# Gelu in one ScalarE activation, with the mask rows and the ranks in another order

**Profiler page.** One profiled execution on the slowest core, in us unless ns is written; L12 is line 12 of the kernel. 1 busy time (PEld: TensorE's weight loads), 2 busy tenths in 40 slices (PEclk: granted clock), 3 DMA queues, 4 the chain that ended last, 5 costly groups with the idle time before them and its releaser, 6 DMA issues.

```text
span 223.5 us, 5332 instructions; the slowest of 8 cores (222.7 to 224.3 us)
## 1 busy us (share of the span) xinstructions
PE 207.4 (93%) x1813; PEld 121.4 (54%) x1836; DVE 169.9 (76%) x603; ACT 147.3 (66%) x353; POOL 79.6 (36%) x191
## 2 busy tenths in 40 slices
PE   6888998888989999999999999999999999899985
PEld 2558767655755444334533543454455566596762
DVE  6977695597699699998799778978661288778843
ACT  6697593238564775694598668859799844617931
POOL 4863751057595235104511321033244342035010
PEclk9999999999999999999999999999999999999999
DMA  4789999200453131030131000010000000000000
GB/s 111 207 272 252 168 166 171 50 0 25 144 175 117 43 108 41 16 110 3 54 102 61 3 4 0 4 55 1 6 2 4 3 0 0 3 0 3 3 0 23
DMA packets 9973, 14.01 MB, mean 63 GB/s; under 512 B 2153, under 2 KB 7914, under 8 KB 9690
## 3 DMA queue, kind: packets, MB, share of 16 engines
q1 hardware_dynamic: 9946, 13.68, 23.8%
HBM read 8.20 MB, written 1.70 MB: 44 GB/s over the span
## 4 chain that ended last, share of the span: by engine, by line
PE 38%; issue 8%; POOL 4%; ACT 4%; DVE 3%; POOLq 0%; DVEq 0%; ACTq 0%
PE psum L1251 25%; PE psum L1630 11%; ACT shared L1188 1%; POOL rstd L587 1%; POOL shared L687 1%; DVE parts_cmp L768 1%; PE psum L1647 1%; ACT xn L1029 1%; POOL shared L619 1%; ACT parts_cmp L1040 1%; ACT parts_cmp L1045 1%; POOL base L625 0%; DVE stats L993 0%; POOL parts_cmp L687 0%; DVE rope_c L971 0%
## 5 line engine op out<-in xcount | busy, mean ns | idle before, releaser
L954 DVE CUSTOM_DVE_ANT_0 hidden<-psum,diagmask 128x128 bf16<-128x128 f32 (+7 forms) x128 | 89.2, 754 | 14.3 <-PE psum L1251 8.8
L1188 ACT ACTIVATE shared<-psum 128x512 f32<-128x512 f32 x108 | 57.9, 614 | 8.4 <-PE psum L1251 6.9
L1251 PE MATMUL psum<-k,q 128*128 128x512 bf16 (+3 forms) x185 | 47.2, 326 | 2.0 <-issue 1.0
L1251 PE MATMUL psum<-q,k 128*128 128x512 bf16 (+3 forms) x182 | 44.9, 325 | 0.6 <-DMA q<-shift 0.5
L1251 PEld LDWEIGHTS psum<-q,k 128*128 128x128 bf16 x192 | 16.7, 97 | 22.1 <-ACT shared L1188 7.3
L1630 PE MATMUL psum<-shared,v 128*32 128x256 f32 (+1 forms) x480 | 28.4, 362 | 0.2 <-ACT rope_c L1211 0.2
L1251 PE MATMUL psum<-ones 128*128 128x512 bf16 x90 | 24.5, 398 | 2.3 <-DVE ones L896 2.1
L1251 PEld LDWEIGHTS psum<-k,q 128*128 128x128 bf16 x192 | 15.6, 97 | 18.5 <-DVE mx L954 7.1
L687 POOL TENSOR_SCALAR_AFFINE_SELECT shared<-shared 128x512 f32<-128x512 f32 x24 | 15.0, 637 | 29.4 <-ACT shared L1188 22.0
L1188 ACT ACTIVATE parts_cmp<-psum 128x512 f32<-128x512 f32 x36 | 19.7, 604 | 0.2
L1630 PEld LDWEIGHTS psum<-shared,v 128*32 128x32 f32 x480 | 13.2, 109 | 11.1 <-issue 3.5
(11 more groups left out here) (239 smaller groups left out, 361.9 us busy)
## 6 DMA issues: line engine op xcount, KB each, us to landing
k<-qk_parts SPq DMA_DIRECT2D x21, 96.0 KB
q<-qk_parts SPq DMA_DIRECT2D x21, 96.0 KB
q<-q_rest SPq DMA_DIRECT2D x1, 1792.0 KB
k<-k_rest SPq DMA_DIRECT2D x1, 1792.0 KB
qk_parts<-parts_cmp SPq DMA_DIRECT2D x12, 128.0 KB, 2.1
masks<-in_masks SPq DMA_DIRECT2D x1, 1024.0 KB, 8.4
rope_c<-in_rope SPq DMA_DIRECT2D x1, 1024.0 KB, 11.8
xa<-in_x SPq DMA_DIRECT2D x2, 256.0 KB, 3.2
```

The lines of the kernel that those rows point to most:

```text
L954: V.tensor_tensor_reduce(out=junk_v[:, x % 3, 0:n], in0=psum[:, first_bank:first_bank + (n + 511) // 512].rearrange("p a c -> p (a c)")[:, ...
L1188: A.activation(kept(e)[:, n * m:n * m + n, 0:512 // n], bank(BANK_OF["st", e, m][0]).rearrange("p (j q) -> p j q", j=n), ACT.Exp, scale=SC ...
L1251: return M.matmul(out, w, m, start=start, stop=stop)
```

**Timings so far.**

| | us |
|---|---|
| median of 3 runs (lowest, highest) | 227.26 (226.99, 227.66) |
| the profiled execution, its time | 226.24 |
| its span on the slowest core, core 7 (all: 222.7 to 224.3) | 224.3 |
| granted TensorE clock, all cores | 0.997 to 1.000 of full speed |
| TensorE matmuls busy | 207.4 |
| VectorE busy | 169.9 |
| ScalarE busy | 147.3 |

**Reference program.**

```python
x = x + 0.5 * ffn(layernorm(x)); x = x + attn(layernorm(x)); x = x + 0.5 * ffn(layernorm(x))

def ffn(x):
    weights = (x @ router_w)[..., 0] + router_b[0]
    topv, topi = top_k(weights, k=128)            # 0.125 * 1024
    thr = topv[:, -1]; sel_idx = sort(topi[:, :127])
    x_sel, w_sel = x[sel_idx], weights[sel_idx]
    m_sel = attention_mask[sel_idx][:, sel_idx]    # indices past the mask's 512 rows stop at its last
    hn = rmsnorm(x_sel, ln1)
    q, kk = rope(heads(hn @ wq), pos), rope(heads(hn @ wk), pos)
    o = softmax(q @ kk.T / sqrt(8) + m_sel) @ heads(hn @ wv) @ wo
    x1 = x_sel + o
    x2 = x1 + gelu_tanh(rmsnorm(x1, ln2) @ w1) @ w2
    out[sel_idx] = x2 * w_sel
    return out + x * (1 - (weights > thr))
```

**Change tried.**

- `tanh(u*(1+c*u*u))*...` in four steps over two engines becomes one activation `Gelu_apprx_tanh` for each half of the hidden row; the factor of the weight goes from 0.25 to 0.5 with it. A one-element activation of that function stands ahead, behind the copies of the slots; after the gelu of `ffn(0)` a one-element exp follows.
- The mask rows are summed in another order, in two banks, and copied in two halves; the first four heads' scores are made in two pairs, one ahead of the mask columns and one behind.
- In `ffn(1)` ScalarE does its comparisons after two of the last four normalised blocks; TensorE adds ScalarE's counts in another place, and the numbers of `keep_warm` change.

```diff
-WARM_RANKS = (2, 1, 1, 1, 4, 4, 3, 2)
+WARM_RANKS = (2, 1, 1, 1, 1, 1, 4, 3)
 
 HIDDEN = (0, 7)
 SCORES = (0, 1, 4, 5)
+SECOND_PAIR = 7
+ROW_BANKS = (5, 4)
...
-                    if h % HG == 0:
-                        ve.wait_ge(sc_ps, HG * f + h // HG + 1)
-                    V.tensor_tensor_reduce(out=sc[:, h, 0:KEEP], in0=bank(SCORES[h // HG], 128 * (h % HG), 128 * (h % HG) + KEEP),
+                    if h % HG == 0 or h == 2:
+                        ve.wait_ge(sc_ps, (G + 1) * f + h // HG + 1 + (h >= 2))
+                    at, to = (SECOND_PAIR, h - 2) if h in (2, 3) else (SCORES[h // HG], h % HG)
+                    V.tensor_tensor_reduce(out=sc[:, h, 0:KEEP], in0=bank(at, 128 * to, 128 * to + KEEP),
...
-                step(V.tensor_scalar(quarter_w[:], xs[:, AUX_W:AUX_W + 1], 0.25, None, ALU.mult))
+                step(V.tensor_scalar(half_w[:], xs[:, AUX_W:AUX_W + 1], 0.5, None, ALU.mult))
...
                 V.tensor_tensor(hn[:], bank(TURNED[4], 0, 128), x1t[:], ALU.mult).then_inc(hn_ready, 1)
-                for n in range(2):
-
-                    us = slice(F // 2 * n, F // 2 * n + F // 2)
-                    ve.wait_ge(usq_ready, 2 * f + n + 1)
-                    V.scalar_tensor_tensor(usq[:, us], usq[:, us], 1.0, bank(HIDDEN[n], 0, F // 2), ALU.add, ALU.mult).then_inc(arg_ready, 1)
-                for n in range(2):
-                    us = slice(F // 2 * n, F // 2 * n + F // 2)
-                    ve.wait_ge(tanh_ready, 2 * f + n + 1)
-                    V.scalar_tensor_tensor(gel[:, us], th[:, us], 1.0, bank(HIDDEN[n], 0, F // 2), ALU.add, ALU.mult).then_inc(gel_ready, 1)
-
                 ve.wait_ge(x2_ps, f + 1)
-                V.scalar_tensor_tensor(proc[:, 0:cols], bank(1, 0, cols), quarter_w[:, 0:1], x1w[:, 0:cols],
+                V.scalar_tensor_tensor(proc[:, 0:cols], bank(1, 0, cols), half_w[:, 0:1], x1w[:, 0:cols],
...
                     h = 1 - n
                     ac.wait_ge(nmr_ready, NORM_AT[norm_of[f]] + n + 1)
-                    normalised_tokens(range(HB * h, HB * h + HB), xn_ready, xa)
-                later_weights(f)
+                    if f == 1 and n == 1:
+                        normalised_tokens(range(2), xn_ready, xa)
+                        later_weights(f)
+                        normalised_tokens(range(2, HB), xn_ready, xa)
+                    else:
+                        normalised_tokens(range(HB * h, HB * h + HB), xn_ready, xa)
+                if f == 0:
+                    later_weights(f)
...
+                def rows_copied(n):
+                    ac.wait_ge(u_ps, 2 * f + n + 1)
+                    A.activation(umask[:, 2 * n:2 * n + 2].rearrange("p n s -> p (n s)"), bank(ROW_BANKS[n], 256 * n, 256 * n + 256), ACT.Copy).then_inc(u_ready, 1)
+
+                rows_copied(0)
...
-                ac.wait_ge(u_ps, f + 1)
-                A.activation(umask[:].rearrange("p n s -> p (n s)"), bank(5), ACT.Copy).then_inc(u_ready, 1)
+                rows_copied(1)
...
+                A.activation(early_exp[:], ln1[:, 0:1], ACT.Gelu_apprx_tanh)
                 ac.wait_ge(x1t_ps, f + 1)
                 A.activation(x1t[:], bank(2, 0, D), ACT.Copy, scale=ln2[:, 0:1]).then_inc(x1t_ready, 1)
                 for n in range(2):
                     us = slice(F // 2 * n, F // 2 * n + F // 2)
                     ac.wait_ge(hid_ps, 2 * f + n + 1)
-                    A.activation(usq[:, us], bank(HIDDEN[n], 0, F // 2), ACT.Square, scale=float(np.sqrt(0.044715))).then_inc(usq_ready, 1)
-                for n in range(2):
-                    us = slice(F // 2 * n, F // 2 * n + F // 2)
-                    ac.wait_ge(arg_ready, 2 * f + n + 1)
-                    A.activation(th[:, us], usq[:, us], ACT.Tanh, scale=float(np.sqrt(2.0 / np.pi))).then_inc(tanh_ready, 1)
+                    A.activation(gel[:, us], bank(HIDDEN[n], 0, F // 2), ACT.Gelu_apprx_tanh).then_inc(gel_ready, 1)
+                if f == 0:
+                    A.activation(early_exp[:], ln1[:, 0:1], ACT.Exp)
...
+                    def greater_counts(n):
+
+                        k = ON_SCALAR[n]
+                        if f == 0 and n == 0:
+                            pe.wait_ge(minus_ready, 1)
+                        pe.wait_ge(greater_ready, len(ON_SCALAR) * f + n + 1)
+                        for i in range(k + 1, NB):
+                            at = CMP_AT[k] + 128 * (i - k)
+                            mm(cols[:, i:i + 1], cmp[:, at:at + 128], minus_one[:], start=False, stop=False)
+
+                    def greater_rows():
+                        return mm(cols[:, ON_SCALAR[-1]:ON_SCALAR[0] + 1], ident[:], greater[:], start=False, stop=(f == 1))
+
                     for n, k in enumerate(BY_HALVES):
                         if n == HB and f == 1:
                             weight_copy(range(HB, NB))
                             weight_rows(1, 1, 0)
                             weight_copy(ON_SCALAR[:1])
+                        if n == NB - 1:
+                            greater_counts(0)
+                            if f == 0:
+                                greater_counts(1)
+                                greater_rows()
                         keep_warm(WARM_RANKS[n], 7)
                         pe.wait_ge(cmp_ready, NB * f + n + 1)
                         for i in range(k, k + 1 if k in ON_SCALAR else NB):
                             at = CMP_AT[k] + 128 * (i - k)
-                            mm(cols[:, i:i + 1], cmp[:, at:at + 128], ones_bf[:, 0:1], start=False, stop=False)
-                    pe.wait_ge(minus_ready, 1)
-                    for n, k in enumerate(ON_SCALAR):
-                        pe.wait_ge(greater_ready, len(ON_SCALAR) * f + n + 1)
-                        for i in range(k + 1, NB):
-                            at = CMP_AT[k] + 128 * (i - k)
-                            mm(cols[:, i:i + 1], cmp[:, at:at + 128], minus_one[:], start=False, stop=False)
-                    mm(cols[:, ON_SCALAR[-1]:ON_SCALAR[0] + 1], ident[:], greater[:], start=False).then_inc(rank_ps, 1)
+                            last = mm(cols[:, i:i + 1], cmp[:, at:at + 128], ones_bf[:, 0:1], start=False,
+                                      stop=(f == 0 and n == NB - 1 and i == NB - 1))
+                    if f == 1:
+                        greater_counts(1)
+                        last = greater_rows()
+                    last.then_inc(rank_ps, 1)
...
                 def mask_rows(c, ks):
 
-                    if ks[0] == MB - 1 and c == 0:
+                    if ks[-1] == MB - 1 and c == 0:
                         pe.wait_ge(end_ready, f + 1)
                     if f == 0 and c == 0 and ks[0] == 0:
                         pe.wait_ge(loaded_m, 16)
                     for k in ks:
-                        last = mm(columns_of(5, c), masks[:, k, 128 * c:128 * c + 128], slot_columns(k),
-                                  start=(c == 0 and k == 0), stop=(c == MB - 1 and k == MB - 1))
-                    if c == MB - 1 and k == MB - 1:
+                        last = mm(columns_of(ROW_BANKS[c // 2], 2 * (c // 2) + c % 2), masks[:, k, 128 * c:128 * c + 128], slot_columns(k),
+                                  start=(c % 2 == 0 and k == 0), stop=(c % 2 == 1 and k == MB - 1))
+                    if c % 2 == 1 and ks[-1] == MB - 1:
                         last.then_inc(u_ps, 1)
 
                 def mask_columns():
-                    pe.wait_ge(u_ready, f + 1)
                     for k in range(MB):
+                        if k % 2 == 0:
+                            pe.wait_ge(u_ready, 2 * f + k // 2 + 1)
                         last = mm(bank(3, 256, 384), umask[:, k], slot_columns(k), start=(k == 0), stop=(k == MB - 1))
                     last.then_inc(msel_ps, 1)
...
+                def first_scores(n):
+
+                    pe.wait_ge(qt_ready, f + 1)
+                    pe.wait_ge(ktm_ready_v, 2 * f + 1)
+                    mm(bank((SCORES[0], SECOND_PAIR)[n], 0, 256), qt[:], ktm[:, 2 * n:2 * n + 2].rearrange("p h k -> p (h k)")).then_inc(sc_ps, 1)
...
                 mask_end()
                 mask_rows(0, first[2:])
+                mask_rows(1, first[:1])
                 pe.wait_ge(ht_ready, f + 1)
                 mm(bank(7, 0, 2 * D), ht[:], fqkv[:, 0:2 * D]).then_inc(qk_ps, 1)
-                mask_rows(1, first)
-                mask_rows(2, first)
+                mask_rows(1, first[1:])
+                mask_rows(0, end)
+                mask_rows(1, end)
+                mask_rows(2, range(MB))
+                mask_rows(3, first[:2])
                 pe.wait_ge(qk_ready, f + 1)
                 M.transpose(bank(2, 0, D), qk[:, D:2 * D], ident[:]).then_inc(kt_ps, 1)
                 M.transpose(bank(6, D, 2 * D), qk[:, 0:D], ident[:]).then_inc(qt_ps, 1)
-                mask_rows(3, first)
-                for c in range(MB):
-                    mask_rows(c, end)
-                scores(0)
```

(16 more changed lines are left out.)

**Outcome.** Faster: a run takes 1.1% less time than it did.

The changed kernel takes 224.20 us (median of 6 executions, 223.10 to 225.29), the kernel before beside it 227.01 us (6 executions, 225.88 to 227.66). The ratio is 0.9888, 95% interval 0.9862 to 0.9915: about 2.5 us less. The forecast was 225.8 us with a range from 224.5 to 227.1.

A forecast was written before the change was run, and what follows sets the result against it. The chain of single steps bounds the chosen-token stage, run before and behind a TensorE-bound attention. Terms: 0.9 + 1.1 + 0.35 - 0.45 - 0.35 = 1.55 us less, 225.8 us with a little lost; range 224.5 to 227.1.

The forecast's parts named there:

- Gelu, last stage: From ScalarE's squares to TensorE's product with the second weight, last stage: two activations of 0.42 us each, 0.9 us less.
- Gelu, first run: The same step in the stage's run before the attention: product start from 41.31 to about 40.2, 1.1 us less.
- Table loads: ScalarE's 1.28 us load with its one-element activation fits 2.08 us idle ahead of the transposed rows; exp's reload also idle.
- The strongest way to slower: Table loads land on the path in both runs, 1.3 us each, plus the mask's delay: 228.2 us; chance of slower 0.08.
- Ranks: TensorE's wait for ScalarE's counts, last stage: signs started two tokens earlier save some 0.35 us; nothing gained in first run.
- Mask rows: Ten blocks in the rotation of q and k, not six: mask at VectorE 0.45 us later, 0.35 in first run.

**Why the prediction was wrong in its size.**

The direction was right. The time came out at 224.2 us, a ratio of 0.9888 to the kernel before, where 225.8 was forecast with a range down to 224.5. The step that failed is that of the mask: it was put 0.80 us later in all, and it cost 0.24 us in all.

The main cause of the gain is the gelu part, one activation in place of four steps, with fewer warming matmuls behind the hidden product: put into the kernel before by itself, it measured a ratio of 0.9875 (0.9840 to 0.9910) and took 2.17 us off the mean span (first to last instruction of a core, averaged over all cores and executions), as much as the whole change took (2.15). In both runs of the stage TensorE starts the second product sooner after ScalarE starts on the hidden rows: 0.46 us for 1.80 in the first run, 0.91 for 1.79 in the last. Two things had to go for it, the three extra steps between ScalarE and VectorE and the warming matmuls behind the hidden product. With those four and five warming matmuls left in, the shorter gelu measured only a ratio of 0.9968, and the steps were 1.33 and 1.78 us. The warming matmuls were not taken out by themselves. In the kernel before, what TensorE waited for last was VectorE in both runs, in the first at 41.31 and in the last stage so (core 7):

```profile
219.55 0.97 PEld L1251 LDWEIGHTS psum<-fw,hidden 128*128 128x128 f32 x8 [0.22 <-DVE hidden L880]
```

So by the trace the warming matmuls alone held nothing up. In the last stage, though, the two waits ended almost together: with the shorter gelu and the warming matmuls left in, the step was still 1.78 us for 1.79.

- **Gelu, last stage: 0.9 us forecast, 0.88 measured.** That the base product of TensorE and the second activation would end together held.
- **Gelu, first run: 1.1 us forecast, 1.34 measured.** The mechanism was right and the size was off by 0.24. The product was put some 0.7 us behind ScalarE's start; in the trace the one warming matmul left was through when the first half of the gelu was ready, 0.46 us after the start.
- **Table loads: forecast to fit the idle time, and they did.** The strongest way to slower (both on the path, 1.3 us each) did not come about. It was further away than the forecast had it: with the early load taken out, the load fell into the next idle time and the kernel measured a ratio of 0.9866, no slower than with it.
- **Ranks: 0.35 us forecast in the last stage, 0.39 measured; nothing forecast in the first run, nothing found.** With the old numbers of warming matmuls put back in the changed kernel, 0.30 of the 0.39 us were left. In the first run the ranks come 0.64 us earlier and the copy for the query projection waits for ScalarE's clearing all the same. What the forecast left out is TensorE's clock. On some cores it falls to 0.50 for about three microseconds of the last stage, which brings the core's mean granted clock under 0.9945; such a core is said to dip. The ranks part by itself gave 224.56 us on the 17 of 80 core spans with a dip and 223.11 us on the others. In the changed kernel 6 of 48 core spans dip, and they average 222.40 us against 221.30; over all cores that is 0.14 us. The dips go with the fewer warming matmuls among the ranks: with the old numbers put back 1 of 48 dips. Counts this small point to that cause and do not show it.
- **Mask rows: this is the step that failed.** The forecast had the mask 0.45 and 0.35 us later at VectorE, 0.80 us in all. It came 0.14 us earlier in each run. The transposes of k and q did go back, but by 0.64 us and not 0.9, and the way from there to the mask became 0.78 us shorter where 0.45 was reckoned in for the last stage. Three sizes were wrong. First, the six blocks of mask rows of the kernel before were said to fill the rotation of q and k already, but TensorE still idled 0.22 us behind them, as its core 7 shows in the last stage:

```profile
201.02 0.14 PEld L1385 LDWEIGHTS psum<-ident,qk 128*128 128x128 f32 x1 [0.22 <-DVE qk L815]
```

  Second, the ten blocks took 2.33 us of weight loads (198.60 to 200.93, core 2 of the changed kernel), 0.23 each, and not 0.25 as six blocks in 1.50 us suggest. The weight loads of the six had taken 1.52 us, so ten took 0.81 us more, and 0.22 of that went into the idle time. Third, behind the transposes the first scores wait for the first of VectorE's two products of keys and head mask. The pair takes 2.14 us, but the first takes 0.69 us of it and the second 1.53, where an even half would be 1.07. The forecast also missed a cost: the product for v now follows the second pair of scores, so the first exponential starts 0.92 us after the mask and not 0.66. The net is 0.12 us later in each run, 0.24 in all, and not 0.80.

With these sizes the same sum gives 1.34 + 0.88 + 0.39 - 0.24 = 2.37 us less, where the forecast had 1.55. Of the gap of 0.82 us the mask makes 0.56, the first run's gelu 0.24 and the rest 0.02. The attention in between passed the first run's gain on: the gelu part alone took 2.17 us off the mean span, against 2.22 in its two steps.

The forecast was counted from 227.26 us; beside the changed kernel the kernel before took 227.01. From there 2.37 us less makes 224.64 us, still inside the range. That the time came out 0.44 us lower, and with it below the range, is within what the ratio leaves open (1.9 to 3.1 us less), and no step accounts for it.

What stays open: the new order of the mask rows, the only edit to the kernel before, took the time of the slowest core down to a ratio of 0.9969 (0.9949 to 0.9989), while the mean span went up by 0.11 us and the path in the trace became longer. No run tells what made the slowest core better there.

**What to carry to other kernels.**

When a chain through other engines is shortened, look at what stands in the waiting engine's own queue: the filler put there for the old wait becomes the new limit. Here the shorter gelu gave 0.5 us in all until the warming matmuls behind it were taken out, and 2.2 us then. Read each step of a grouped row by itself before halving it, and look for idle time behind a step that seems to fill a wait. Where filler is taken out, look at the granted clock of every core: among the ranks the smaller numbers came with dips, behind the hidden product they did not (none in 32 core spans with the gelu part alone).

**What the runs showed of the hardware.**

- The granted clock of TensorE fell from 1.00 to 0.50 on single cores in the last stage, for about three microseconds. In the profiled execution of the changed kernel it fell on two cores; in the microsecond before the gather TensorE was busy 0.35 us on each of the eight, so that stretch does not tell them apart. The sixteen matmuls of the gather took 3.57 us on one of the two and 2.20 us at full clock. With 4, 4, 3 and 2 warming matmuls ahead of the last four comparisons a dip was seen in 1 of 240 core spans of the kernels with some or all of the other edits and in 7 of 288 of the kernel before, with 1, 1, 4 and 3 in 27 of 160. The Trainium skill, "TensorE: Matmul & The Clock Gate", "Part 1: The HAM clock gate", says that activity releases the throttle and that the two levels are 1.2 and 2.4 GHz; the rows with 0.50 and 1.00 agree.
- Taking the dips away gained nothing that could be measured: the old numbers in the changed kernel brought them from 6 of 48 to 1 of 48 and the mean span from 221.43 to 221.47 us. The ranks came 0.09 us later on every core, and each such mean has a standard error of about 0.12 us.
- A table load of ScalarE starts before the wait of the activation that needs it, not behind it: with the early load taken out it starts 0.02 us after the activation ahead, in both runs of the stage.
- Two VectorE products of one shape (128x512, the turned keys times the masks of four heads each), one right behind the other, took 0.69 and 1.53 us on every core of every profile. GpSimd made the same product for four other heads beside them; in the last stage of core 2 of the changed kernel it ended at 203.25 and VectorE's second at 203.80. Whether the second waits for GpSimd was not tried.
